# A small PSUM accumulator that rotates over four banks, and its copy moved from ScalarE to VectorE

## The chip, the cores and the metric

One Trainium2 chip, all 8 cores. Each core takes 8192 of the 65536 tokens (two sequences of 4096) and works alone. The time is that of the slowest core, in microseconds (us). TensorE is PE in the profile, ScalarE is ACT, VectorE is DVE, GpSimd is POOL, SyncE is SP.

## What is computed

```python
x = layernorm(x + attn(x))                      # q, k, v, o: 1024x1024, 16 heads of 64
x = layernorm(x + x @ W.T + b + (x @ V_r) @ C.T)  # W 1024x1024, rank 32 correction
# attn: blocks of 128 tokens; each sees itself (causal) and the block before it
```

The rank 32 correction is what the change touches: `x @ V_r` is 32 values per token, `C` brings them back to 1024.

## The kernel before

One turn of the main loop (`gi`) handles one block of 128 tokens; 64 blocks per core and two turns to drain. It is a software pipeline of three depths: in turn `gi` the attention of block `gi`, the output projection and first layernorm of block `gi-1`, and the feed-forward of block `gi-2`. Four turns make a stage (`wt_ = gi % 4`, 16 stages). A stage's first turn begins with the Q, K and V projections of its four blocks (lines 645 and 666). Its input, `xfm`, is written in the stage before: in turn `wt_` = 2 POOL casts (line 597), and SP issues 32 transposing DMAs (line 604).

The order on PE within a turn is fixed by the order in which the code emits:

1. `post_A1`, `post_X`: 16 transposes (lines 377, 408); at `wt_` = 0 then the projections.
2. Scores (line 708), eight groups g = 0 to 7, four small matmuls each, into PSUM bank `ps[g % 4]`. ACT takes the exponential of each bank (line 729; line 723 with half the columns in the first block of a sequence). Group g+4 waits for the exponential of group g.
3. `post_XR` (line 425): eight matmuls 32 x 128 into columns 128 to 255 of `ps[0]`, then a copy of those 32 x 128 values to `xr` in SBUF (line 431).
4. `post_A2` (line 394): 16 matmuls of 512 columns, `p0` and `p1`.
5. Row sums of the exponentials (line 765), after DVE has masked all eight groups in one operation (line 746).
6. DVE: reciprocal (773), then `post_B1` (453) reads `p0` and `p1`; PE goes on with `post_CORR` (474, reads `xr`), the attention output (809) and `post_C1` (487), 16 matmuls of 512 columns.

After that the layernorms run on ACT and DVE. Each engine's queue is in order. A wait is derived from a record for each buffer (`Res`): the writer of a bank waits for the bank's last readers, whatever columns they used. Each DVE, ACT and POOL operation also waits for the one before it on its engine.

Of the kernel before, what the change touches and what calls it, by code (L numbers as in the profile page):

```python
# [10 lines left out]
AF = mybir.ActivationFunctionType  # L11
# [92 lines left out]
def build_program(n_windows=64):  # L104
# [22 lines left out]
    kb = KB()  # L127
# [9 lines left out]
    vr = S("vr", [128, NCH, 32], BF16)  # L137
# [31 lines left out]
    x2fm = S("x2fm", [128, 2, NCH, W], BF16)  # L169
    xr = S("xr", [32, 128], BF16)  # L170
# [7 lines left out]
    ps = [P(f"ps{i}", [128, 512], F32) for i in range(4)]  # L178
# [15 lines left out]
    R = {name: Res() for name in  # L194
         ["xb0", "xb1", "xb2", "xb3", "xfm", "qfm", "kfm", "kprev", "v",
          "vprev", "ao", "aofm", "r16", "y1", "y2",
          "x2_0", "x2_1", "x2b_0", "x2b_1", "x2fm_0", "x2fm_1", "xr",
          "u0", "u1", "p0", "p1", "stgA", "stgB", "stgC",
          "cols1", "cols2", "ident", "m01", "ones"]}
# [8 lines left out]
    with ctx:  # L208
        t = kb.emit("gp", lambda e: e.memset(ident[:], 0.0), inc="gp")
        t = kb.emit("gp", lambda e: e.affine_select(  # L210
            out=ident[:], in_=ident[:], compare_op=ALU.not_equal, fill=1.0,
            base=0, pattern=[[-1, 128]], channel_multiplier=1),
            waits=[t], inc="gp")
# [3 lines left out]
            out=m01[:], in_=m01[:], compare_op=ALU.is_gt, fill=1.0,  # L217
            base=0, pattern=[[-1, 128]], channel_multiplier=1),
            waits=[t], inc="gp")
# [36 lines left out]
        for oc in range(NCH):  # L256
            buf, res = stg[i % 2]
            tok = kb.emit("sy", lambda e, s=wf_h[oc * 128:(oc + 1) * 128, :], b=buf:
                          e.dma_start(out=b[:], in_=s), waits=res.wr(),
                          inc=f"di{i % 2}", n=16)  # L260
            res.did_wr(tok)
            tok = kb.emit("ve", lambda e, b=buf: e.tensor_copy(out=xb[:, 0, :], in_=b[:]),
                          waits=res.rd() + R["xb0"].wr(), inc="ve")
# [3 lines left out]
            fns = [  # L267
                (lambda e, ci=ci, pb=p0bf: e.transpose(
                    pb[0:128, ci * 128:(ci + 1) * 128],
                    xb[:, 0, ci * 128:(ci + 1) * 128], ident[:]))  # L270
                for ci in range(NCH)]
            tok = kb.group("pe", fns,
                           waits=R["xb0"].rd() + R["ident"].rd() + R["p0"].wr(),
                           inc="pe")
            R["xb0"].did_rd(tok)
            R["p0"].did_wr(tok)
            tok = kb.emit("ac", lambda e, oc=oc, pb=p0bf: e.activation(
                wt[:, :, oc * 128:(oc + 1) * 128],
                pb[0:128, 0:1024].rearrange("p (c f) -> p c f", c=NCH), AF.Copy),
                waits=R["p0"].rd(), inc="ac")  # L280
# [3 lines left out]
        for oc in range(NCH):  # L284
            buf, res = stg[i % 2]
            tok = kb.emit("sy", lambda e, s=cm_h[oc * 128:(oc + 1) * 128, :], b=buf:
                          e.dma_start(out=b[:, 0:32], in_=s), waits=res.wr(),
                          inc=f"di{i % 2}", n=16)
            res.did_wr(tok)
            tok = kb.emit("ve", lambda e, b=buf: e.tensor_copy(  # L290
                out=xb[:, 0, 0:32], in_=b[:, 0:32]),
                waits=res.rd() + R["xb0"].wr(), inc="ve")
# [3 lines left out]
            tok = kb.emit("pe", lambda e, pb=p1bf: e.transpose(  # L296
                pb[0:32, 0:128], xb[:, 0, 0:32], ident[:]),
                waits=R["xb0"].rd() + R["ident"].rd() + R["p1"].wr(), inc="pe")
            R["xb0"].did_rd(tok)
            R["p1"].did_wr(tok)  # L300
            tok = kb.emit("ac", lambda e, oc=oc, pb=p1bf: e.activation(
                ct[:, oc * 128:(oc + 1) * 128], pb[0:32, 0:128], AF.Copy),
                waits=R["p1"].rd(), inc="ac")
# [3 lines left out]
        for src_h, dst in [(bq_h, bqc), (bk_h, bkc), (bv_h, bvc)]:  # L307
            for c in range(NCH):
                tok = kb.emit("sy", lambda e, s=src_h[c * 128:(c + 1) * 128], d=dst, c_=c:
                              e.dma_start(out=d[:, c_:c_ + 1],  # L310
                                          in_=s.rearrange("(p o) -> p o", o=1)),
                              inc="dc", n=16)
                w_toks.append(tok)
        tok = kb.emit("sy", lambda e: e.dma_start(out=bo_row, in_=bo_h.rearrange("(o f) -> o f", o=1)), inc="dc", n=16)
        w_toks.append(tok)
        tok = kb.emit("sy", lambda e: e.dma_start(out=bf_row, in_=bf_h.rearrange("(o f) -> o f", o=1)), inc="dc", n=16)
# [3 lines left out]
                          waits=[("dc", rows_di)], inc="ve")  # L320
        for half in range(2):
            bank = p0 if half == 0 else p1
            bres = R["p0"] if half == 0 else R["p1"]
            fns = [
                (lambda e, ci=ci, b=bank, h=half: e.matmul(
                    b[0:1, 0:512], bvb[:, ci:ci + 1],
                    wo[:, ci, h * 512:(h + 1) * 512],
                    start=(ci == 0), stop=(ci == NCH - 1)))
                for ci in range(NCH)]
            tok = kb.group("pe", fns,  # L330
                           waits=[bvb_tok] + w_toks[24:32] + bres.wr(), inc="pe")
            bres.did_wr(tok)
            tok = kb.emit("ve", lambda e, b=bank, h=half: e.tensor_tensor(
                out=bo_row[0:1, h * 512:(h + 1) * 512], in0=b[0:1, 0:512],
                in1=bo_row[0:1, h * 512:(h + 1) * 512], op=ALU.add),
                waits=bres.rd() + [("dc", rows_di)], inc="ve")
            bres.did_rd(tok)
            kb.emit("ve", lambda e, h=half: e.tensor_copy(
                out=bcomb[:, h * 512:(h + 1) * 512],
                in_=bo_row[0:1, h * 512:(h + 1) * 512]), inc="ve")  # L340
        bffn_tok = kb.emit("ve", lambda e: e.tensor_copy(out=bffn[:], in_=bf_row),
                           waits=[("dc", rows_di)], inc="ve")
        for row_bf, bc in [(bcomb, bcomb_bc), (bffn, bffn_bc)]:
            for half in range(2):
                bank = p0 if half == 0 else p1
                bres = R["p0"] if half == 0 else R["p1"]
                tok = kb.emit("pe", lambda e, b=bank, h=half, rb=row_bf: e.matmul(
                    b[:], ones_r[:], rb[:, h * 512:(h + 1) * 512],
                    start=True, stop=True),
                    waits=[("ve", kb.cnt["ve"])] + bres.wr() + R["ones"].rd(),  # L350
                    inc="pe")
                bres.did_wr(tok)
                tok = kb.emit("ve", lambda e, b=bank, h=half, d=bc: e.tensor_copy(
                    out=d[:, h * 512:(h + 1) * 512], in_=b[:]),
                    waits=bres.rd(), inc="ve")
# [64 lines left out]

        def post_XR(gi):
            pw = gi % 2
            x2fm_r = R[f"x2fm_{pw}"]
            s0res = R["s0"]
            fns = [(lambda e, ci=ci, pw=pw: e.matmul(  # L425
                ps[0][0:32, 128:256], vr[:, ci, :], x2fm[:, pw, ci, :],
                start=(ci == 0), stop=(ci == NCH - 1))) for ci in range(NCH)]
            tok = kb.group("pe", fns, waits=x2fm_r.rd() + s0res.wr(), inc="pe")
            x2fm_r.did_rd(tok)
            s0res.did_wr(tok)  # L430
            tok = kb.emit("ac", lambda e: e.activation(
                xr[:], ps[0][0:32, 128:256], AF.Copy),
                waits=s0res.rd() + R["xr"].wr(), inc="ac")
            s0res.did_rd(tok)
            R["xr"].did_wr(tok)

# [175 lines left out]
        for gi in (range(NW + 2) if PHASE >= 1 else []):  # L612
# [12 lines left out]
            if att and wt_ == 0:  # L625
                if st == 0:
                    cast_xb(0)
                if st > 0:
                    tok = kb.emit("gp", lambda e: e.tensor_copy(
                        out=kprev[:], in_=kfm[:, :, 3 * W:4 * W]),  # L630
                        waits=R["kfm"].wr() + R["kprev"].wr(), inc="gp")
                    R["kprev"].did_wr(tok)
                    R["kfm"].did_rd(tok)
                    tok = kb.emit("gp", lambda e: e.tensor_copy(
                        out=vprev[:], in_=v_sb[:, 3, :]),
                        waits=R["v"].wr() + R["vprev"].wr(), inc="gp")
# [3 lines left out]
                for dst, wmat, bias, dres in [(qfm, wq, bqc, R["qfm"]),  # L640
                                              (kfm, wk, bkc, R["kfm"])]:
                    for co in range(NCH):
                        bank = p0 if co % 2 == 0 else p1
                        bres = R["p0"] if co % 2 == 0 else R["p1"]
                        fns = [(lambda e, ci=ci, b=bank, co=co, wm=wmat: e.matmul(  # L645
                            b[:], wm[:, ci, co * 128:(co + 1) * 128],
                            xfm[:, ci, :], start=(ci == 0), stop=(ci == NCH - 1)))
                            for ci in range(NCH)]
                        tok = kb.group("pe", fns,
                                       waits=R["xfm"].rd() + bres.wr()  # L650
                                       + (setup_done if gi == 0 else []), inc="pe")
                        R["xfm"].did_rd(tok)
                        bres.did_wr(tok)
                        tok = kb.emit("ac", lambda e, b=bank, co=co, d=dst, bi=bias:
                                      e.activation(d[:, co, :], b[:], AF.Identity,  # L655
                                                   bias=bi[:, co:co + 1]),
                                      waits=bres.rd()
                                      + (dres.wr() if co == 0 else []), inc="ac")
# [3 lines left out]
                for half in range(2):  # L662
                    for tc in range(STW):
                        bank = p0 if (tc % 2) == 0 else p1
                        bres = R["p0"] if (tc % 2) == 0 else R["p1"]
                        fns = [(lambda e, ci=ci, b=bank, tc=tc, h=half: e.matmul(  # L666
                            b[:], xfm[:, ci, tc * W:(tc + 1) * W],
                            wv[:, ci, h * 512:(h + 1) * 512],
                            start=(ci == 0), stop=(ci == NCH - 1)))
                            for ci in range(NCH)]  # L670
                        tok = kb.group("pe", fns, waits=R["xfm"].rd() + bres.wr(),
                                       inc="pe")
# [5 lines left out]
                                      waits=bres.rd()  # L678
# [232 lines left out]
```

How the kernel before makes its waits and increments, by code:

```python
        def run(engine_obj, eng_name):  # L845
            for fn, ws, inc_sem, inc_n in kb.ops[eng_name]:
                for sname, val in ws:
                    engine_obj.wait_ge(sems[sname], val)
                inst = fn(engine_obj)
                if inc_sem:
                    inst.then_inc(sems[inc_sem], inc_n)
```

## Time and profile before

| | |
|---|---|
| time, median of 3 runs | 2503.31 us (2503.11 to 2504.72) |
| profiled execution, its own time | 2506.27 us |
| its span on the slowest core (core 6) | 2504.7 us |
| spans of the eight cores | 2476.7 to 2504.7 us |
| PE busy | 1778.1 us, 71% |
| ACT busy | 1048.0 us, 42% |
| DVE busy | 594.1 us, 24% |
| mean granted TensorE clock | 0.84 of full |

No engine is busy throughout. The span is set by a chain that goes from engine to engine, so what counts is which wait ends last in each stretch of a turn.

### The profile page before, as it was taken

Reading aid. Unit: us, or ns where it says so; the run is one execution under the profiler, and the core shown is the slowest. Engines: PE = TensorE matmul, PEld = TensorE weight load, DVE = VectorE, ACT = ScalarE, POOL = GpSimd, SP = SyncE. Lnnn points to the kernel's source line nnn. Section 1 sums busy time; section 2 is a strip of 40 time slices with the busy share of each in tenths; the row PEclk is TensorE's granted clock in tenths of the full one; section 3 lists DMA queues with packets and bytes.
Section 4 is the critical chain, followed back from the end, with each engine's and each line's share of the span. In section 5 each row is a group of like instructions: output and inputs, shape, how many; then the busy total and the mean of one; then the engine's idle time right before and its main releaser. Section 6 shows DMA issues by size and latency. Waiting matters only on the chain.

```text
span 2504.7 us, 37321 instructions; the slowest of 8 cores (2476.7 to 2504.7 us)
## 1 busy us (share of the span) xinstructions
PE 1778.1 (71%) x12733; PEld 907.3 (36%) x12924; DVE 594.1 (24%) x1582; ACT 1048.0 (42%) x1701; POOL 419.6 (17%) x297
## 2 busy tenths in 40 slices
PE   0117786877869687776878687786868777787875
PEld 0003443333434333343443333343433334344332
DVE  1110304132130313223130313213031322313032
ACT  1202435354443534444443435344353444444343
POOL 0010212112020312103021211202031210302112
PEclk9978697888879797887979788787979888797987
DMA  6521010102011110202011010201111020201000
GB/s 178 160 49 37 24 46 25 61 18 68 10 43 34 37 49 21 65 10 76 9 31 46 24 62 18 68 9 38 39 36 50 21 65 10 76 9 30 13 18 34
DMA packets 111296, 107.62 MB, mean 43 GB/s; under 512 B 89602, under 2 KB 89602, under 8 KB 111108
## 3 DMA queue, kind: packets, MB, share of 16 engines
q1 hardware_dynamic: 101892, 71.66, 10.0%
q0 software_dynamic: 9216, 33.56, 3.4%
q8 instruction: 106, 1.74, 0.3%
q14 instruction: 82, 0.67, 0.1%
HBM read 54.81 MB, written 33.55 MB: 35 GB/s over the span
## 4 chain that ended last, share of the span: by engine, by line
PE 44%; SPq 26%; ACT 9%; DMA 7%; DVE 5%; issue 5%; POOL 4%; ACTq 0%; DVEq 0%; POOLq 0%
SPq L604 25%; PE p L645 19%; PE p L666 9%; PE p L394 6%; PE p L487 6%; ACT ep L729 4%; DMA xfm<-xb 2%; DVE y L453 2%; ACT aofm L543 2%; ACT outb L580 2%; PE ps L425 1%; POOL y L440 1%; POOL y L498 1%; PE u L809 1%; DVE y L513 1%
## 5 line engine op out<-in xcount | busy, mean ns | idle before, releaser
L543 ACT ACTIVATE aofm<-y 128x1024 bf16<-128x1024 f32 x128 | 135.3, 1057 | 552.2 <-DVE y L453 402.3
L746 DVE TENSOR_TENSOR ep<-ep,m 128x2048 bf16<-128x2048 bf16 x64 | 88.0, 1374 | 1158.1 <-ACT ep L729 1020.9
L645 PE MATMUL p<-xfm,wq 128*128 128x512 bf16 x1007 | 252.3, 415 | 146.5 <-DMA xfm<-xb 145.7
L525 POOL DMA_DIRECT2D out<-outb x64 | 36.7, 573 | 1782.8 <-DVE x2fm L414 1654.9
L729 ACT ACTIVATE ep<-ps 128x512 bf16<-128x512 f32 x496 | 296.1, 597 | 83.0 <-PE ps L708 8.4
L708 PE MATMUL ps<-qfm,kfm 64*128 64x128 bf16 x1792 | 172.4, 253 | 221.4 <-ACT ep L729 217.8
L487 PE MATMUL p<-wt,x2fm 128*128 128x512 bf16 x961 | 311.9, 496 | 6.0 <-issue 2.7
L394 PE MATMUL p<-wo,aofm 128*128 128x512 bf16 x960 | 291.6, 470 | 20.5 <-issue 20.5
L666 PE MATMUL p<-wv,xfm 128*128 128x512 bf16 x1008 | 222.8, 379 | 0.8
L645 PE MATMUL p<-xfm,wk 128*128 128x512 bf16 x993 | 222.0, 379 | 1.6
L645 PEld LDWEIGHTS p<-xfm,wq 128*128 128x128 bf16 x1024 | 106.2, 105 | 287.8 <-issue 189.6
L655 ACT ACTIVATE qfm<-p,bqc 128x512 bf16<-128x512 f32 x128 | 87.9, 687 | 291.6 <-PE p L645 291.6
L708 PEld LDWEIGHTS ps<-qfm,kfm 64*128 64x128 bf16 x1792 | 106.9, 107 | 270.1 <-issue 265.3
L487 PEld LDWEIGHTS p<-wt,x2fm 128*128 128x128 bf16 x1024 | 120.3, 122 | 179.1 <-issue 128.3
L394 PEld LDWEIGHTS p<-wo,aofm 128*128 128x128 bf16 x1024 | 115.4, 118 | 181.7 <-issue 124.7
L440 POOL TENSOR_TENSOR y<-x_sb,bcomb_bc 128x1024 f32<-128x1024 f32 x64 | 136.4, 2131 | 111.4 <-ACT x L580 106.8
L666 PEld LDWEIGHTS p<-wv,xfm 128*128 128x128 bf16 x1024 | 100.1, 98 | 120.9
L645 PEld LDWEIGHTS p<-xfm,wk 128*128 128x128 bf16 x1024 | 100.1, 98 | 120.9
L655 ACT ACTIVATE kfm<-p,bkc 128x512 bf16<-128x512 f32 x128 | 87.9, 687 | 133.1 <-PE p L645 133.1
L498 POOL TENSOR_TENSOR y<-x,bffn_bc 128x1024 f32<-128x1024 f32 x64 | 135.8, 2121 | 13.5 <-POOL y L440 13.4
L676 ACT CAST v_sb<-p 128x512 bf16<-128x512 f32 x128 | 74.9, 585 | 144.7 <-PE p L666 143.3
L474 PE MATMUL p<-ct,xr 32*128 32x512 bf16 x128 | 50.2, 394 | 113.0 <-DVE y L453 112.5
(81 smaller groups left out, 1643.9 us busy)
## 6 DMA issues: line engine op xcount, KB each, us to landing
x_sb<-x SPq DMA_DIRECT2D x16, 2048.0 KB, 7.9
out<-outb POOLq DMA_DIRECT2D x64, 512.0 KB, 3.0
xfm<-xb SPq DMA_TRANSPOSE x512, 2.3
y<-Wq SPq DMA_DIRECT2D x8, 512.0 KB, 4.6
y<-Wk SPq DMA_DIRECT2D x8, 512.0 KB, 4.6
y<-Wv SPq DMA_DIRECT2D x8, 512.0 KB, 4.4
y<-Wo SPq DMA_DIRECT2D x8, 512.0 KB, 4.3
y<-Wf SPq DMA_DIRECT2D x8, 512.0 KB, 4.4
```

The lines of the kernel that those rows point to most:

```text
L394: fns = [(lambda e, ci=ci, b=bank, h=half: e.matmul(b[:], aofm[:, ci, :], wo[:, ci, h * 512:(h + 1) * 512], start=(ci == 0), stop=(ci == N ...
L440: tok = kb.emit("gp", lambda e, w_=wt_, p_=par: e.tensor_tensor(out=y1[:], in0=x_sb[:, p_, w_, :], in1=bcomb_bc[:], op=ALU.add), waits=R[" ...
L487: fns = [(lambda e, ci=ci, b=bank, h=half, pw=pw: e.matmul(b[:], x2fm[:, pw, ci, :], wt[:, ci, h * 512:(h + 1) * 512], start=False, stop=( ...
L498: tok = kb.emit("gp", lambda e, pw=pw: e.tensor_tensor(out=y2[:], in0=x2[:, pw, :], in1=bffn_bc[:], op=ALU.add), waits=R["y2"].wr() + R[f" ...
L543: tok = kb.emit("ac", lambda e: e.activation(aofm[:].rearrange("p c f -> p (c f)"), ybuf[:], AF.Square, accum_out=cols[:, C_VAR:C_VAR + 1] ...
L604: tok = kb.emit("sy", lambda e, w2=w2, c=c: e.dma_start_transpose(xfm[:, c, w2 * W:(w2 + 1) * W], xb[:, w2, c * 128:(c + 1) * 128]), waits ...
L645: fns = [(lambda e, ci=ci, b=bank, co=co, wm=wmat: e.matmul(b[:], wm[:, ci, co * 128:(co + 1) * 128], xfm[:, ci, :], start=(ci == 0), stop ...
L655: e.activation(d[:, co, :], b[:], AF.Identity, bias=bi[:, co:co + 1]),
L666: fns = [(lambda e, ci=ci, b=bank, tc=tc, h=half: e.matmul(b[:], xfm[:, ci, tc * W:(tc + 1) * W], wv[:, ci, h * 512:(h + 1) * 512], start= ...
L708: e.matmul(b[:, r:r + 128], ks, qs, start=True, stop=True))
L729: tok = kb.emit("ac", lambda e, b=bank, g=g: e.activation(ep[:, g, :], b[:], AF.Exp, scale=0.125), waits=bres.rd() + eres.wr(), inc="ac")
L746: tok = kb.emit("ve", lambda e, epc=ep_cur: e.tensor_tensor(out=epc, in0=epc, in1=m01[:].unsqueeze(1).broadcast_to([128, 16, 128]), op=ALU ...
```

## The change

`post_XR` no longer uses `ps[0]` in each turn: block `gi` uses `ps[gi % 4]`, so its matmuls wait for the exponential that read that bank last. The copy of the 32 x 128 result to `xr` is a VectorE `tensor_copy` and no longer a ScalarE activation. The place of both in the order of emission is the same.

```diff
         def post_XR(gi):
             pw = gi % 2
+            bi = gi % 4
             x2fm_r = R[f"x2fm_{pw}"]
-            s0res = R["s0"]
-            fns = [(lambda e, ci=ci, pw=pw: e.matmul(
-                ps[0][0:32, 128:256], vr[:, ci, :], x2fm[:, pw, ci, :],
+            s0res = R[f"s{bi}"]
+            fns = [(lambda e, ci=ci, pw=pw, bi=bi: e.matmul(
+                ps[bi][0:32, 128:256], vr[:, ci, :], x2fm[:, pw, ci, :],
                 start=(ci == 0), stop=(ci == NCH - 1))) for ci in range(NCH)]
             tok = kb.group("pe", fns, waits=x2fm_r.rd() + s0res.wr(), inc="pe")
             x2fm_r.did_rd(tok)
             s0res.did_wr(tok)
-            tok = kb.emit("ac", lambda e: e.activation(
-                xr[:], ps[0][0:32, 128:256], AF.Copy),
-                waits=s0res.rd() + R["xr"].wr(), inc="ac")
+            tok = kb.emit("ve", lambda e, bi=bi: e.tensor_copy(
+                out=xr[:], in_=ps[bi][0:32, 128:256]),
+                waits=s0res.rd() + R["xr"].wr(), inc="ve")
```

## Rows read from the trace of the kernel before

**Rows 1.** The page's chain that ended last: shares of the span.

```profile
PE 44%; SPq 26%; ACT 9%; DMA 7%; DVE 5%; issue 5%; POOL 4%; ACTq 0%; DVEq 0%; POOLq 0%
```

**Rows 2.** The way into the next stage: POOL's first cast, SP's transposes.

```profile
1135.58 1.04 POOL L597 CAST xb<-x_sb 128x1024 bf16<-128x1024 f32 x1 [0.25 <-POOL y L498]
1136.81 42.23 SPq L604 DMA_TRANSPOSE xfm<-xb  x32
```

**Rows 3.** PE's start of a stage: the stage after that one, and the shortest wait.

```profile
1181.51 1.01 PE L645 MATMUL p<-xfm,wq 128*128 128x512 bf16 x2 [7.99 <-DMA xfm<-xb]
320.71 1.55 PE L645 MATMUL p<-xfm,wq 128*128 128x512 bf16 x4 [3.94 <-DMA xfm<-xb]
```

**Rows 4.** PE in one turn (gi 25): start, us, operations, [idle before, releaser].

```profile
1106.64 0.58 PE L708 MATMUL ps<-qfm,kfm 64*128 64x128 bf16 x4 [4.13 <-ACT ep L729]
...
1109.16 0.58 PE L708 MATMUL ps<-qfm,kfm 64*128 64x128 bf16 x4 [0.16 <-ACT ep L729]
1109.90 1.01 PE L425 MATMUL ps<-x2fm,vr 128*32 128x128 bf16 x8 [0.16 <-ACT ep L729]
1111.24 4.25 PE L394 MATMUL p<-wo,aofm 128*128 128x512 bf16 x15 [0.33 <-issue]
1115.33 0.94 PE L765 MATMUL u<-ones_c,ep 128*128 128x1 bf16 x32
1117.66 0.37 PE L474 MATMUL p<-ct,xr 32*128 32x512 bf16 x1 [1.38 <-DVE y L453]
```

**Rows 5.** Waits of the whole run: for whom, us, times, longest.

```profile
PE ps L425 <- ACT ep L729: 12.5, 61, 0.4
```

**Rows 6.** DVE in turn gi 25.

```profile
1112.09 1.23 DVE L746 TENSOR_TENSOR ep<-ep,m 128x2048 bf16<-128x2048 bf16 x1 [5.99 <-ACT ep L729]
1116.38 0.26 DVE L773 RECIPROCAL r<-u 128x16 f32<-128x16 f32 x1 [3.07 <-PE u L765]
```

**Rows 7.** ACT: all eight exponentials of gi 24, then the end of gi 25's and what follows.

```profile
1082.15 5.80 ACT L729 ACTIVATE ep<-ps 128x512 bf16<-128x512 f32 x8
1107.67 4.32 ACT L729 ACTIVATE ep<-ps 128x512 bf16<-128x512 f32 x6 [0.42 <-ACT ep L729]
1112.13 0.27 ACT L431 ACTIVATE xr<-ps 32x128 bf16<-32x128 f32 x1
1118.47 1.06 ACT L543 ACTIVATE aofm<-y 128x1024 bf16<-128x1024 f32 x1 [6.07 <-DVE y L453]
```

**Rows 8.** Groups of instructions: count, busy us, mean ns, idle before.

```profile
L729 ACT ACTIVATE ep<-ps 128x512 bf16<-128x512 f32 x496 | 296.1, 597 | 83.0 <-PE ps L708 8.4 <-ACT ep L729 2.6 <-ACT outb L580 0.9
...
L431 ACT ACTIVATE xr<-ps 32x128 bf16<-32x128 f32 x64 | 17.0, 266 | 11.9 <-PE ps L425 2.3 <-ACT ep L729 0.8
...
L290 DVE CAST xb<-y 128x32 bf16<-128x32 f32 x8 | 1.5, 181 | 7.6 <-DMA y<-Cm 3.9 <-PE p L296 2.4 <-PE p L268 1.4
L353 DVE CAST bffn_bc<-p 128x512 bf16<-128x512 f32 x2 | 1.4, 692 | 1.7 <-PE p L347 1.7
```

**Rows 9.** ACT in the first block of the second sequence (gi 32).

```profile
1368.81 4.09 ACT L723 ACTIVATE ep<-ps 128x256 bf16<-128x256 f32 x8
```

**Rows 10.** Core 6 by stretches: length, then PE busy (x), PEld, DVE, ACT, POOL, granted clock, DMA.

```profile
1105.90:1112.90 7.00, 5.00 (x28) 2.88 (x30) 1.01 (x2) 5.04 (x9) 4.83 (x3) 0.52 0.20 78
1113.00:1119.80 6.80, 4.98 (x78) 3.10 (x78) 2.52 (x10) 1.15 (x2) 0.00 (x0) 1.00 0.00 0
```

**Rows 11.** Core 1, PE, turns gi 27 to 30: lines 394 and 487 of each.

```profile
1150.67 4.81 PE L394 MATMUL p<-wo,aofm 128*128 128x512 bf16 x16
1159.69 5.30 PE L487 MATMUL p<-wt,x2fm 128*128 128x512 bf16 x16
1221.47 5.25 PE L394 MATMUL p<-wo,aofm 128*128 128x512 bf16 x16
1231.02 3.62 PE L487 MATMUL p<-wt,x2fm 128*128 128x512 bf16 x16
1244.44 5.70 PE L394 MATMUL p<-wo,aofm 128*128 128x512 bf16 x16
1254.36 3.62 PE L487 MATMUL p<-wt,x2fm 128*128 128x512 bf16 x16
1267.78 5.98 PE L394 MATMUL p<-wo,aofm 128*128 128x512 bf16 x16
1278.93 5.53 PE L487 MATMUL p<-wt,x2fm 128*128 128x512 bf16 x16
```

**Rows 12.** Spans and mean granted clock of two cores.

```profile
core 1: 2476.7 us, clock 0.843
...
core 6: 2504.7 us, clock 0.842
```

## The prediction

> **What bounds the kernel now.** I read the page's chain first, then the timeline of each engine over one stage, then the groups by line and the other cores. The chain [rows 1] goes through no single engine: 44% PE, 26% SP's queue, and pieces of ACT, DVE, DMA and POOL. Drawn over one stage it reads: PE does the projections, then turns `wt_` 0 and 1 whole; in turn 2 the chain leaves PE for POOL's cast, runs down SP's 32 transposes, and comes back to PE at the next stage's first matmul. The rows for that: cast at 1135.58, transposes issued from 1136.81 for 42.23 us [rows 2], PE's next stage at 1181.51 after 7.99 us of idle [rows 3]. So what PE, ACT and DVE lose in turns 0, 1 and the start of turn 2 moves the cast and with it everything. What they lose later in turn 2 and in turn 3 goes into the idle before the next stage, 7.99 us here and 3.94 us in the stage where it is shortest [rows 3].
>
> Inside a turn, look at the score stretch [rows 4]. PE is fed by ACT there: each group of four score matmuls starts 0.16 us after the last one's end, released by an exponential. The XR group (line 425) also starts on such a release, at 1109.90, and the 16 projection matmuls of line 394 follow it. It waits for the exponential of g = 4, the last reader of `ps[0]`; this is a wait of 0.2 us at most turns (12.5 us in 61 times) [rows 5]. From there on PE works through to the row sums (15 of the 16 records of line 394 are in the trace, the 0.33 us ahead of them is the missing one), and DVE, ACT and the second half of the turn hang on that: the reciprocal at 1116.38 was released by PE [rows 6], line 453 released line 474 [rows 4]. A delay of XR is thus a delay of the turn, at the full rate.
>
> **The change, part by part.**
>
> *The bank.* Exponentials follow each other at a fixed distance: eight in 5.80 us, one of 0.597 us, so (5.80 - 0.60) / 7 = 0.743 us [rows 7, 8]. Bank `ps[bi]` was last read by exponential g = 4 + bi. XR of block `gi-2` runs in turn `gi`, so bi = (gi - 2) % 4: turn `wt_` = 0 has bi 2, turn 1 has bi 3, turn 2 has bi 0, turn 3 has bi 1. XR's start moves by bi x 0.743 us:
>
> - turn 0: 1.49 us, on the chain
> - turn 1: 2.23 us, on the chain (XR at about 1112.1 in place of 1109.90, after the last exponential, which ended at 1111.99 [rows 7])
> - turn 2: nothing
> - turn 3: 0.74 us, into the idle before the next stage (at least 3.94 us [rows 3]), so nothing, except in the last stage, where no stage follows and it counts
>
> Stage 0 has no XR in turns 0 and 1. That leaves 15 stages. Fourteen turns 0 give 14 x 1.49 = 20.8; the one at gi 32 has shorter exponentials, eight in 4.09 us, about 0.53 apart [rows 9], so 1.06. Turn 1: 15 x 2.23 = 33.4. Last stage's turn 3: 0.7. Together 56.0 us. Queued behind XR on PE are line 394, the row sums, 474, 809 and 487, so the whole rest of the turn; ACT and DVE wait for them already, and POOL and SP's queue behind those.
>
> Could the wait be argued away, since XR uses other columns than what is read last? No: the kernel's record is by bank, and the columns 128 to 255 are among those that the exponential reads.
>
> *The copy leaves ACT.* It takes 0.266 us 64 times [rows 8]. It ran right behind the last exponential, at 1112.13, and after it ACT was idle for 6.07 us until line 453 was done [rows 7]. So leaving out 0.27 us gains nothing; 6 us of idle cover it.
>
> *The copy on DVE.* No row has this shape there. A cast of 128x32 takes 0.18 us, one of 128x512 out of PSUM 0.69 us [rows 8]; the result lies between, and I take 0.27, what ACT needed. It stands in DVE's queue ahead of the mask (line 746), so the mask now also waits for XR. In turn 1: XR ends at 1110.91 + 2.23 = 1113.14, copy done by about 1113.5 (1113.9 at 0.69), mask of 1.23 us done by 1114.8 to 1115.2. The row sums that need it start after line 394, at 1115.33 + 2.23 = 1117.56 [rows 4, 6]. At least 2.3 us of line 394's matmuls cover it: nothing. If that cover were gone, each us that it was short by would be a us in each such turn. `xr` itself is needed only at 1117.66 + 2.23. In turns with bi 0 and 1 the copy lies inside DVE's idle of 5.99 us.
>
> *The granted clock.* It stood at 0.52, which is the 1.2 GHz level, through the score stretch and the start of line 394, and at 1.00 (2.4 GHz) right after [rows 10]; PE had been idle for 4.13 us before that stretch. So 16 matmuls of line 394 take 4.81 us, with some at either level. The added idle comes between the scores and line 394, and I can't tell from its place when the clock will rise. Core 1 shows what other phases do to the same work [rows 11]. Its regular turn has 4.81 + 5.30 = 10.11 us for lines 394 and 487. The three that follow have 5.25 + 3.62 = 8.87, 5.70 + 3.62 = 9.32 and 5.98 + 5.53 = 11.51. Against 10.11 that is -1.24, -0.79 and +1.40. For 30 delayed turns the ends are -37 and +42 us. The added idle makes the late start of line 394 likely, 5.98; for line 487 I take 3.62 and 5.30 in equal parts, 4.46. The sum is 10.44, +0.33 a turn, 30 x 0.33 = +10 us. That phase alone is worth tens of us is also seen in the cores: 2476.7 and 2504.7 us for the same instructions at the same mean clock [rows 12].
>
> (The Trainium skill, TensorE: Matmul & The Clock Gate, section HAM oscillation, says that pauses in PE's work put the clock back to the low level again and again, and that each loop pass pays for the rise anew. It speaks against this change. The trace agrees that each turn pays; taken at the upper end of these rows it is the rival of the clock below, and without the clock the sum is 56.)
>
> **Sum.** 56 + 10 = 66 us. On the profiled execution's 2506.3 us that is 2572; the median of the runs shown is 3 us below it, so 2569 on that scale.
>
> **The rivals.**
>
> - *The clock takes more.* Every delayed turn goes like the worst row of core 1, +1.40: 56 + 42 = 98, 2601 us. For it: the pause before line 394 gets longer in just these turns. Against: in two of core 1's three odd turns line 487 gave back 1.68 us.
> - *The clock gives back.* Every delayed turn goes like the best, -1.24: 56 - 37 = 19, 2522 us. For it: a regular turn as core 6 has it is not the cheapest. Against: that best turn was entered from the projections at the full clock, which turn 1 isn't.
> - *The wait is hidden.* If something else released line 394 as late as the last exponential, or if it were turns 2 and 3 that got the long waits, nothing would be seen: 2503. Against: line 394 follows XR with nothing else between [rows 4].
> - *Faster: ACT's queue was the limit.* If the copy stood between the exponentials and the next operation on the chain, its removal would give 0.27 and the distance of 0.15 to the next operation (0.743 - 0.597), 64 x 0.42 = 27 us, and 2476 if the bank costs nothing. It decides only if ACT's idle before line 543 is near nothing, and it is 6.07 us [rows 7].
> - *The mask becomes late.* DVE's copy would have to take over 2.5 us; at 3 us, 30 turns lose about another 15 to 20: 2585 to 2590.
>
> **Chances and range.** The forecast, 56 us with a clock term between -20 and +28, that is 2539 to 2587: 0.72. More from the clock, up to 2601: 0.12. The clock gives back more: 0.09. Hidden: 0.03. ACT's relief: 0.02. The mask: 0.02. The range goes from 2530 to 2596, which takes in most of both clock cases. No change can be told from a gain or loss of 0.2% (5 us) here. Slower is the forecast, both clock cases and the mask, 0.94 with a little taken off for what I don't see; same 0.03; faster 0.03.
>
> **What the changed profile would show.** XR's wait for the exponential grows from 12.5 us to about 12.5 + 16 x (1.49 + 2.23 + 0.74), some 80 us. XR starts 0.15 us after exponential g = 7 in each turn `wt_` = 1, and at its old place in turn 2. The score stretches keep 0.743 us. Stages get 3.7 us longer, up to 5 with the clock. PE's idle before a stage stays near 8 us, less 0.7. The mask runs after a DVE copy of 0.2 to 0.4 us and nobody waits for it. The prediction is wrong if line 394 starts no later than before in turns 0 and 1, if the idle before the stages shrinks by what the turns lose, or if lines 394 and 487 together change by more than 1 us a turn.

## The result, and the profile after

The changed kernel takes 2560.95 us, the one before 2505.02 us (medians of ten runs each); the ratio is 1.0221, 95% interval 1.021 to 1.0231. That is 55 us slower (53 to 58); the forecast was 66 us, 2569. The spans of its eight cores go from 2529.6 to 2562.0 us (before: 2476.7 to 2504.7). In some executions of any of these kernels half of the cores show a lower granted clock and the time is longer; every ratio here compares executions without that.

A line was added above, so the numbers of the changed kernel's lines are one higher from there on: 426 for 425, 488 for 487, 730 for 729, 747 for 746. Lines 377 to 414 keep theirs.

The waits of the whole run, for whom, then us, times, longest:

```profile
DVE xr L432 <- PE ps L426: 1057.9, 64, 55.7
PE p L646 <- DMA xfm<-xb: 128.2, 13, 35.8
PE ps L426 <- ACT ep L730: 80.1, 61, 2.4
DVE ep L747 <- DVE xr L432: 7.9, 46, 0.2
```

The third row answers to [rows 5]: XR's wait for an exponential went from 12.5 to 80.1 us, longest 0.4 to 2.4. The first and last say that DVE's copy always waits for XR, and that in 46 turns the mask waits for the copy.

The timelines of core 0, the slowest, columns as in [rows 4]. PE in a turn `wt_` = 0 (gi 24):

```profile
1099.65 1.01 PE L426 MATMUL ps<-x2fm,vr 128*32 128x128 bf16 x8 [1.85 <-ACT ep L730]
1100.99 5.62 PE L394 MATMUL p<-wo,aofm 128*128 128x512 bf16 x15 [0.33 <-issue]
1106.45 0.94 PE L766 MATMUL u<-ones_c,ep 128*128 128x1 bf16 x32
```

DVE in the same turn:

```profile
1100.77 0.28 DVE L432 CAST xr<-ps 32x128 bf16<-32x128 f32 x1 [55.70 <-PE ps L426]
1101.22 1.23 DVE L747 TENSOR_TENSOR ep<-ep,m 128x2048 bf16<-128x2048 bf16 x1 [0.17 <-DVE xr L432]
```

PE in the turn after (`wt_` = 1, gi 25):

```profile
1125.16 0.58 PE L709 MATMUL ps<-qfm,kfm 64*128 64x128 bf16 x4 [0.16 <-ACT ep L730]
1128.14 1.01 PE L426 MATMUL ps<-x2fm,vr 128*32 128x128 bf16 x8 [2.40 <-ACT ep L730]
```

ACT in that turn:

```profile
1122.19 5.81 ACT L730 ACTIVATE ep<-ps 128x512 bf16<-128x512 f32 x8
1137.48 1.06 ACT L544 ACTIVATE aofm<-y 128x1024 bf16<-128x1024 f32 x1 [9.49 <-DVE y L454]
```

See three things. The eight exponentials still take 5.81 us: 0.743 apart, as in [rows 7]. XR starts at 1128.14, that is 0.14 us after the last of them has ended (1122.19 + 5.81), and its idle of 2.40 us is 2.24 above the usual 0.16; in turn 0 it is 1.85, or 1.49 above the 0.36 that XR's idle has in the same turn of the kernel before. And DVE's copy takes 0.28 us, after which the mask is done at 1102.45, four microseconds before the row sums of line 766 start.

### The profile page after: what moved, and what is told of

Read it like the earlier page. It is cut to its first block, busy times and chain, and to the rows that moved or that the text cites. A ratio compares the mean times of both kernels' runs of the same rounds, so it can differ in the third digit from the quotient of the medians.

```text
span 2562.0 us, 37258 instructions; the slowest of 8 cores (2529.6 to 2562.0 us)
## 1 busy us (share of the span) xinstructions
PE 1776.4 (69%) x12733; PEld 913.2 (36%) x12924; DVE 613.5 (24%) x1646; ACT 1031.4 (40%) x1637; POOL 419.5 (16%) x297
## 4 chain that ended last, share of the span: by engine, by line
PE 44%; SPq 21%; ACT 13%; DVE 7%; issue 6%; DMA 6%; POOL 3%; ACTq 1%; DVEq 0%; POOLq 0%
SPq L605 20%; PE p L646 18%; PE p L667 9%; PE p L394 8%; ACT ep L730 6%; PE p L488 5%; ACT aofm L544 3%; DVE y L454 2%; ACT outb L581 2%; PE ps L426 2%; DVE y L514 1%; DMA xfm<-xb 1%; PE u L810 1%; PE u L766 1%; POOL y L441 1%
## 5 line engine op out<-in xcount | busy, mean ns | idle before, releaser
L394 PE MATMUL p<-wo,aofm 128*128 128x512 bf16 x960 | 324.8, 512 | 20.8 <-issue 20.8
L432 DVE CAST xr<-ps 32x128 bf16<-32x128 f32 x64 | 17.8, 279 | 1057.9 <-PE ps L426 1057.9
L488 PE MATMUL p<-wt,x2fm 128*128 128x512 bf16 x961 | 263.2, 434 | 7.5 <-issue 5.5
L394 PEld LDWEIGHTS p<-wo,aofm 128*128 128x128 bf16 x1024 | 124.1, 127 | 207.0 <-issue 168.7
L488 PEld LDWEIGHTS p<-wt,x2fm 128*128 128x128 bf16 x1024 | 108.4, 110 | 144.6 <-issue 67.7
```

Source lines behind the costliest of these rows:

```text
L394: fns = [(lambda e, ci=ci, b=bank, h=half: e.matmul(b[:], aofm[:, ci, :], wo[:, ci, h * 512:(h + 1) * 512], start=(ci == 0), stop=(ci == N ...
L488: fns = [(lambda e, ci=ci, b=bank, h=half, pw=pw: e.matmul(b[:], x2fm[:, pw, ci, :], wt[:, ci, h * 512:(h + 1) * 512], start=False, stop=( ...
```

## The experiments

All are made from the changed or the earlier kernel by a few lines. Besides the ratio of the times I use one length read from each trace: from PE's first matmul of a stage's Q projection to POOL's first cast for the stage after (line 597 or 598), mean over stages 1 to 14 and the eight cores. It contains turns 0 and 1 and the start of turn 2, which is the part of a stage that the prediction puts on the chain. Before it is 97.32 us, after 101.32. It is taken over all records of each trace, as are the other means over cores below; no single view prints them. The column "us" is the ratio less one, times 2505. "Waits" is what the prediction's count gives for it, with the shorter exponentials of gi 32 spread over the 14 stages. "Rest" is what the waits leave over.

| kernel | ratio (95%) | us | stretch, change | waits | rest |
|---|---|---|---|---|---|
| changed | 1.0221 (1.021 to 1.0231) | +55 | +4.00 | +3.69 | +0.31 |
| rotation, copy on ACT | 1.0181 (1.0106 to 1.0256) | +45 | +3.50 | +3.69 | -0.19 |
| copy on DVE alone | 0.9961 (0.9918 to 1.0004) | -10 | -0.01 | 0 | -0.01 |
| shifted rotation | 1.0034 (1.0023 to 1.0046) | +9 | +0.97 | +0.74 | +0.23 |
| always bank 3 | 1.0225 (1.0163 to 1.0287) | +56 | +4.22 | +4.42 | -0.20 |
| turn 1 alone | 1.006 (1.0038 to 1.0082) | +15 | +1.46 | +2.23 | -0.77 |
| turn 0 alone | 1.0151 (1.0124 to 1.0178) | +38 | +3.05 | +1.46 | +1.59 |
| own bank u1 | 0.9913 (0.9895 to 0.9932) | -22 | -0.50 | -0.52 | +0.02 |
| u1, XR early | 0.9807 (0.9785 to 0.9828) | -48 | -2.81 | -2.40 | -0.41 |
| u1, XR early, copy on ACT | 0.9841 (0.9817 to 0.9865) | -40 | -2.12 | -1.56 | -0.56 |

**The two halves of the change apart.** First the rotation with the copy left on ScalarE:

```diff
-            tok = kb.emit("ve", lambda e, bi=bi: e.tensor_copy(
-                out=xr[:], in_=ps[bi][0:32, 128:256]),
-                waits=s0res.rd() + R["xr"].wr(), inc="ve")
+            tok = kb.emit("ac", lambda e, bi=bi: e.activation(
+                xr[:], ps[bi][0:32, 128:256], AF.Copy),
+                waits=s0res.rd() + R["xr"].wr(), inc="ac")
```

> The bank rotates as in the changed kernel; the copy to xr stays on ScalarE. If the XR group's wait for the exponential is the whole cause, this is as slow as the changed kernel: 56 us over the one before, 2561 (2555 to 2568). Rival (the copy on VectorE makes the mask late and costs part of it): 10 us or more faster than the changed kernel, 2551 or less. Rival (the copy's removal from ScalarE gained something): slower than the changed kernel, by up to 64 x 0.42 = 27 us.

The ratio is 1.0181, that is 2550 us: below the range of the waits' theory (2555 to 2568), and where the rival of the late mask was to lie. But the interval is wide, 2532 to 2569, and takes in both. In the changed kernel's trace nothing waits for the mask in turns 0 and 1 (over all cores it is done at least 2.4 us ahead of the row sums), so it isn't that rival. The XR waits are the changed kernel's:

```profile
PE ps L426 <- ACT ep L730: 79.4, 61, 2.7
```

The times alone don't exclude that the copy's place is worth up to 29 us. The stretch narrows it: 3.50 of the 4.00 us are there with the copy on ScalarE. The 0.50 us that are left, 7 us in 14 stages, stay unexplained; 0.36 of them lie between a stage's first projection and XR of its turn 0, and XR waits there as in the changed kernel. Then the copy alone:

```diff
-            bi = gi % 4
+            bi = 0
```

> Always bank 0 as before; only the copy goes to VectorE. Waits theory: no change, 2505 within 5 us, since 6 us of idle follow the copy on ScalarE and 2 us of matmuls cover it on VectorE. Rival (ScalarE was relieved): up to 27 us faster, 2478. Rival (VectorE's queue is hurt): slower by more than 5 us.

Ratio 0.9961, 10 us faster with an interval that just includes 1. By the times alone this is outside the 5 us that were allowed, but in the stretch it is 97.31 against 97.32 us, and the mean span over the eight cores is 2488.0 against 2489.6. The rotation makes the loss. Moving the copy alone does nothing that can be seen; with the rotation it leaves open the 7 us above.

**Where the waits lie.** The same rotation, shifted by two:

```diff
-            bi = gi % 4
+            bi = (gi + 2) % 4
```

> As the changed kernel, but the rotation is shifted by two, so turn wt_ = 0, 1, 2, 3 of each stage has bank 0, 1, 2, 3. The added waits per stage are as long in all (4.46 us), but 3.71 of them now fall in turns 2 and 3. Theory of the hidden turns: only turn 1 counts, 15 x 0.74 = 11, and the last stage's turns 2 and 3, 3.7: +15 us, 2520 (2510 to 2530), and the idle before each stage's first projection shrinks from about 8 to 4.3 us. Rival (each wait counts wherever it lies): about 67 us, 2572. Rival (the rotation itself costs, as by the clock's phase): near 2561 as the changed kernel.

Its first measurement was 1.0007 (0.9966 to 1.0048), so it was measured again:

> The shifted rotation once more, as its first measurement had an interval of 0.8%. Theory of the hidden turns: +15 us by the waits, with what the clock gave back in other runs +2 to +15, ratio 1.001 to 1.006. Rival (waits in turns 2 and 3 count): ratio 1.02 or more.

Now 1.0034 (1.0023 to 1.0046), 9 us. Its waits, on its slowest core:

```profile
PE ps L426 <- ACT ep L730: 83.9, 61, 2.7
PE p L646 <- DMA xfm<-xb: 73.9, 11, 35.4
PE p L646 <- DVE x2fm L414: 8.5, 2, 4.4
PE p L646 <- DVE cols L554: 5.4, 3, 1.9
```

The kernel before has, in place of the last three:

```profile
PE p L645 <- DMA xfm<-xb: 145.7, 16, 37.0
```

XR waits 83.9 us here, more than in the changed kernel, and the kernel is 9 us slower and not 55. The other rows show where the rest went: PE's idle before the projections of stages 1 to 15. Before it is 145.7 - 37.0 (stage 0) = 108.7 us. Here it is 73.9 - 35.4 = 38.5 us that the transposes ended, and 13.9 more in five stages in which DVE was the last: 52 us. So 56 us of cover are gone, and the waits added to turns 2 and 3 are 15 x 3.71 = 56. As a mean over the eight cores the idle went from 96.7 to 44.0 us. The same waits, moved by two turns, cost next to nothing; but in the stages where DVE was the last the cover was used up.

**Every turn with the longest wait.**

```diff
-            bi = gi % 4
+            bi = 3
```

> XR always in bank 3, so it waits for the last exponential in each turn. Theory: 2.23 us in each turn 0 and 1, 30 turns less one shorter, 66 us, and 4.5 in the last stage: +71 us, 2576 (2565 to 2590); PE's idle before a stage shrinks by up to 4.5 us. Rival (a wait in turns 2 and 3 counts as well): 64 turns nearly, 138 us, 2640. Rival (the clock pays some of a longer wait back): under 2560.

```profile
PE ps L426 <- ACT ep L730: 149.6, 61, 2.9
```

Ratio 1.0225, 56 us (41 to 72): 15 below the count, inside the range given (60 to 85) only by its interval, and at the edge of what the rival of the clock says. XR waits 149.6 us in all. The spread of the times is as large as what is missing, but the mean span over the cores says much the same (+58.7 us), and the traces show where it is. The stretch gives 0.20 us a stage less than the count, 3 us in 14. The way from the cast to the next stage's first projection gives 7: it is 44.80 us and not 45.29, as the last transposes land 2.38 us after the last is issued and not 2.92 (mean over cores and stages). The start, up to stage 1, is 4 us shorter than in the one trace of the kernel before. Why the transposes land sooner was not tested.

**One turn of the stage at a time.**

```diff
-            bi = gi % 4
+            bi = 3 if (gi + 2) % 4 == 1 else 0
```

> Bank 3 in the turns wt_ = 1 alone, bank 0 elsewhere. Theory: 15 x 2.23 = 33 us at full rate, 2538; with what the other runs gave back by the clock (up to 12 us) 2525 to 2540. Rival (a long wait is mostly paid back by the clock in this turn): under 2515.

```diff
-            bi = gi % 4
+            bi = 2 if (gi + 2) % 4 == 0 else 0
```

> Bank 2 in the turns wt_ = 0 alone, bank 0 elsewhere. Theory: 14 x 1.49 + 1.06 = 22 us, 2527 (2515 to 2535). If the parts add, this and the run with turn 1 alone make 55 with the last stage's 0.7. Rival (the clock adds in turn 0, which is entered at the full clock, and gives back in turn 1): over 2540 here and under 2520 there.

Both times miss the range of the theory and are about what the second text's rival of the clock says: 2543 us against "over 2540", and 2520, at the edge of "under 2520". (The rival of the first text, under 2515, asked for more than came.) The longer wait, 2.23 us in turn 1, costs 15 us (10 to 21) where 33 were counted; the shorter one, 1.49 in turn 0, costs 38 (31 to 45) where 22 were counted. With the 0.7 of the last stage the two make 54 us, near the changed kernel's 55. Lines 394 and 487 (488 here) show how, on core 1. Turn 1 alone, gi 29:

```profile
1252.85 1.01 PE L426 MATMUL ps<-x2fm,vr 128*32 128x128 bf16 x8 [2.39 <-ACT ep L730]
1253.80 5.40 PE L394 MATMUL p<-wo,aofm 128*128 128x512 bf16 x16
1263.41 3.62 PE L488 MATMUL p<-wt,x2fm 128*128 128x512 bf16 x16
```

Line 394 takes 5.40 us, longer than the regular 4.81 [rows 11]: more of it runs at the low clock. But line 488 takes 3.62 and not 5.30, so the turn comes out 1.1 us shorter than a regular one (9.02 against 10.11). Turn 0 alone, gi 24 and the turn that follows:

```profile
1090.10 1.01 PE L426 MATMUL ps<-x2fm,vr 128*32 128x128 bf16 x8 [1.85 <-ACT ep L730]
1091.04 5.69 PE L394 MATMUL p<-wo,aofm 128*128 128x512 bf16 x16
1100.94 3.62 PE L488 MATMUL p<-wt,x2fm 128*128 128x512 bf16 x16
1113.41 1.01 PE L426 MATMUL ps<-x2fm,vr 128*32 128x128 bf16 x8 [0.16 <-ACT ep L730]
1114.36 5.97 PE L394 MATMUL p<-wo,aofm 128*128 128x512 bf16 x16
1125.51 5.53 PE L488 MATMUL p<-wt,x2fm 128*128 128x512 bf16 x16
```

Here the delayed turn itself is cheap (9.31) and the next one, whose XR waits 0.16 us as ever, is dear: 5.97 + 5.53 = 11.50. From XR's start to the end of line 487, as a mean of the eight cores over all turns from gi 4 on, turns 0 and 1 take 14.51 and 15.55 us before, 14.60 and 14.46 with turn 1 alone, 14.99 and 16.41 with turn 0 alone, and 15.80 and 14.29 in the changed kernel. So against before, both turns together, it is -1.00 in the first, +1.34 in the second, and +0.03 in the changed kernel. The sum of the two would be +0.34. Turn by turn they don't add up: with turn 0 alone most of the loss falls in the turn after (+0.48 and +0.86), in the changed kernel it falls in turn 0 itself (+1.29), and turn 1 gives it back (-1.26).

The two long lines alone, 394 and 487, in the same mean:

| kernel | turn 0 | turn 1 |
|---|---|---|
| before | 9.39 | 10.02 |
| changed | 10.12 | 8.98 |
| turn 1 alone | 9.41 | 9.12 |
| turn 0 alone | 9.56 | 10.52 |
| u1, XR early | 8.83 | 9.05 |

Before the change turn 0 is already the cheaper one.

The granted clock goes with the short line 488. Core 1 of the changed kernel in a turn 1 (gi 29), columns as in [rows 10]:

```profile
1266.90:1270.00 3.10, 3.10 (x14) 1.52 (x15) 1.50 (x2) 0.00 (x0) 0.00 (x0) 0.50 0.00 0
1270.20:1273.20 3.00, 3.00 (x17) 1.28 (x16) 0.00 (x0) 0.00 (x0) 0.00 (x0) 0.79 0.00 0
1273.50:1277.20 3.70, 1.88 (x47) 1.30 (x45) 2.13 (x8) 1.01 (x2) 0.00 (x0) 1.00 0.02 4
1277.40:1281.00 3.60, 3.60 (x26) 1.71 (x23) 2.19 (x5) 2.71 (x4) 0.00 (x0) 1.00 0.00 0
```

Core 1 of the kernel before in such a turn (gi 25):

```profile
1102.20:1105.10 2.90, 2.86 (x13) 1.50 (x14) 0.67 (x1) 2.06 (x4) 1.50 (x1) 0.50 0.03 6
1105.30:1107.90 2.60, 2.60 (x21) 1.30 (x20) 0.36 (x1) 0.00 (x0) 0.00 (x0) 1.00 0.00 0
1108.00:1111.80 3.80, 1.98 (x52) 1.40 (x48) 2.13 (x8) 0.98 (x2) 0.00 (x0) 1.00 0.00 0
1112.10:1115.10 3.00, 3.00 (x13) 1.08 (x10) 1.73 (x4) 2.18 (x4) 0.00 (x0) 0.51 0.00 0
```

Both turns have XR and the first of line 394 at 1.2 GHz (0.50), and a rise during line 394. Both have much the same pause of PE after the row sums, with PE busy for about half of a 3.7 us stretch. In the kernel before the clock falls after it, and line 487 starts at 0.51. In the changed kernel it stays at 1.00 through the pause and through line 488. That pause, with the work around it moved by two microseconds, is followed by a fall in one case and not in the other.

**Without the wait.** XR gets columns of a bank that no exponential reads, at the same place in the order:

```diff
-            s0res = R["s0"]
+            s0res = R["u1"]
...
-                ps[0][0:32, 128:256], vr[:, ci, :], x2fm[:, pw, ci, :],
+                u1[0:32, 128:256], vr[:, ci, :], x2fm[:, pw, ci, :],
```

(This edit is to the kernel before. The copy reads `u1` and is on VectorE, as in the changed kernel; line numbers are those of the kernel before.)

> XR writes the bank u1, whose last reader (line 383, the copy to aofm) is long done, so XR waits for no exponential; its place in the order and the copy on VectorE are as in the changed kernel. Theory: the 56 us of the change are gone and the wait that was there before too, 0.16 us in a turn 1 and 0.36 in a turn 0, 15 of each, 8 us: 2497 (2490 to 2505). Rival (something other than the wait for an exponential holds XR or line 394): near 2561.

Ratio 0.9913 (0.9895 to 0.9932): 22 us faster than before, 77 faster than the changed kernel. All that XR still waits for is its input, twice in the run:

```profile
PE u L425 <- DVE x2fm L414: 8.8, 2, 4.6
```

The stretch is shorter by 0.50 us, as the waits give (0.52), 8 us in all. The time was expected at 2490 to 2505 and came out at 2483, so 14 of the 22 us were not foreseen: the mean span over the cores is 14 us shorter (2475.7 against 2489.6), the slowest core 20 (2484.8 against 2504.7). The cores have come closer together; why was not tested.

**A version that beats both.** PE idles in the score stretch, so XR is issued there, before score group 4:

```diff
+                if g == 4 and gi - 2 >= 0:
+                    post_XR(gi - 2)
                 bank, bres = ps[g % 4], R[f"s{g % 4}"]
...
-            if gi - 2 >= 0 and PHASE >= 4:
+            if gi - 2 >= 0 and not att:
                 post_XR(gi - 2)
```

(The old call is kept only for the two turns that have no scores.)

> As the kernel with u1, and the XR group is issued between score groups 3 and 4, where PE waits for the first exponential anyway. Theory: XR's 0.94 us leave the path of each turn on top of the wait, 30 turns x (0.94 + 0.16 to 0.36), 33 to 39 us: 2468 (2455 to 2485), faster than both kernels. Rival (XR delays score group 4 so that ScalarE runs dry, or line 394 then starts earlier at the low clock and gives the gain back): within 10 us of the kernel before.

Ratio 0.9807 (0.9785 to 0.9828), 48 us faster than before, 2459 us; 33 to 39 were counted, and the time is inside the range. PE on its slowest core, gi 25:

```profile
1108.03 1.01 PE L425 MATMUL u<-x2fm,vr 128*32 128x128 bf16 x8 [4.02 <-DVE x2fm L414]
1108.97 0.79 PE L710 MATMUL ps<-qfm,kfm 64*128 64x128 bf16 x8
...
1111.18 6.24 PE L394 MATMUL p<-wo,aofm 128*128 128x512 bf16 x16
```

ACT there:

```profile
1107.69 5.81 ACT L731 ACTIVATE ep<-ps 128x512 bf16<-128x512 f32 x8
```

XR now waits for its input (line 414) during the time in which PE would wait anyway, ACT keeps its 5.81 us for eight exponentials, and line 394 starts 3.49 us after the first exponential does. As a mean over cores it is 3.28 us in turns 0 and 3.52 in turns 1, where the kernel before has 4.55 and 4.70: 1.27 and 1.18 us less, as counted (1.30 and 1.10). In the turn shown the clock takes something back: line 394 takes 6.24 us, and the granted clock is 0.50 for its first 4 us. That turn is not typical: in the mean over all turns lines 394 and 487 take less than before (table above), which is on the side of the 0.41 us a stage by which this kernel beats the count.

At last the same with the copy to `xr` left on ScalarE:

> The kernel with XR in u1 between score groups 3 and 4, but with the copy to xr on ScalarE, where it now stands between two exponentials. Theory: ScalarE sets the pace of the score stretch, so the copy costs 0.27 + 0.15 us in each turn 0 and 1, 30 x 0.42 = 13 us against the same kernel with the copy on VectorE (ratio 0.9807): ratio about 0.986, 2472. Rival (the copy still costs nothing on ScalarE): ratio 0.979 to 0.982. With the clock as it was seen in the turn experiments, 5 to 20 us either way can lie on top.

Ratio 0.9841 (0.9817 to 0.9865), 8 us slower than with the copy on VectorE (13 were expected), though the intervals overlap. The trace shows the price:

```profile
1112.08 2.83 ACT L731 ACTIVATE ep<-ps 128x512 bf16<-128x512 f32 x4
1115.06 0.27 ACT L431 ACTIVATE xr<-u 32x128 bf16<-32x128 f32 x1
1115.47 2.83 ACT L731 ACTIVATE ep<-ps 128x512 bf16<-128x512 f32 x4
```

From the first exponential's start to the last one's end it is now 6.22 us and not 5.81, 0.41 more; in the stretch, which has two such turns, it is 0.69. The move of the copy, which by itself was worth nothing that could be seen, has a value once XR is issued early.

## Why the prediction was right

- *The bank's wait*: right in place and size. 2.24 and 1.49 us were read for 2.23 and 1.49, 80.1 us of waits in all for "some 80" (the sum as it is written, with 16 stages, gives 83.9; turns 0 and 1 have an XR in 15, which gives 80.1). The last exponential, and no other operation, releases XR in turn 1.
- *Turns 0 and 1 count, 2 and 3 don't*: shown by the shifted rotation, +9 us for waits as long in all. It was not exact at the edge: the prediction let the idle before a stage stay near 8 us, less 0.7. In ten of core 0's fifteen later stages it did, but in the others it came to 0.0 (4.2 before), 2.5, 0.9, 6.7 and 2.4 us, and in the first three of these it wasn't the transposes that PE waited for last. There the end of turn 3 was on the path, and with it turn 3's wait. As a mean over the cores the idle of these stages shrank from 96.7 to 77.0 us, by 20 and not by 11; 56 would have been the sign of being wrong.
- *Both copies cost nothing*: right. DVE's took 0.28 us (0.27 assumed), the mask was ready 4.0 us ahead of the row sums in the turn shown and at least 2.4 in all turns 0 and 1. The copy alone gave 97.31 for 97.32 us in the stretch. Beside the rotation, 0.50 us a stage is left open, as said.
- *The clock*: the term of the sum that was off. +0.33 us was given for each of 30 turns, +10 us in all. In the stretch +0.31 per stage was left beside the waits, about 4 us over 14 stages, and from XR to the end of line 487 turns 0 and 1 together changed by +0.03. The step that failed is the treatment of both turns alike, from one base. Against before, the two turns together change by about -1.0 us per stage where turn 1 alone is delayed and by +1.3 where turn 0 alone is, and in this kernel it comes to nearly nothing. The base of 10.11 us for lines 394 and 487 is that of a turn 3 (gi 27); the turns that were delayed had 9.39 and 10.02, 9.70 in the mean. The forecast level of 10.44 was off too: it became 10.12 and 8.98, 9.55 in the mean. So +0.33 a turn was forecast and -0.15 came. That the two are so near is luck: the base was 0.41 too high, the level 0.89. One of the prediction's own signs of being wrong was a change of these lines by more than 1 us a turn: turn 0 has +0.73, but turn 1 has -1.04. And against "the clock gives back" it said that turn 1 isn't entered from the projections; it was just turn 1 that gave back. The bounds (-37 and +42 us) held for the changed kernel and for every variant.
- *The size as a whole*: 56 us of waits were counted and 55 measured; the forecast with its clock term was 66. That 56 and 55 are so near is in part chance. The mean span over the cores grew by 57.8 us (2489.6 to 2547.4), the slowest core's by 57.3. Within the mean a stage grew by 3.80 us, 53 in 14; the start, up to stage 1, came out 2 us shorter, and the last stage 7 us longer, where 4.5 were counted.

Left open: what decides whether the clock falls in a pause. Rows at either level were read, and no experiment changed the pause alone. That the clock makes the difference between the two turns rests on these rows and on the lengths of lines 394 and 487, not on a run in which the clock was held. Also open is why the last transposes land sooner where XR waits in turns 2 and 3, and where 14 us of the own bank's gain come from.

## What to carry to other kernels

In a kernel that keeps its waits by bank, the choice of a bank is the choice of what to wait for: whoever writes it waits for its last reader, whatever columns that one used. Rotating a small accumulator over banks that are in a rotation already puts it behind the latest reader in some turns (55 us slower here). A bank that lies idle at that time was better than bank 0, bank 3 or the rotation (22 us faster than bank 0), and an earlier place in the order better again (48 us). And before a wait is priced, look in which turn it falls: with 8 us of idle behind it, before the next stage, it cost next to nothing, and two turns earlier the same rotation cost 55 us.

## What was not expected of the hardware

A delay of 1.49 us cost 2.5 us a stage (38 us in 15), and one of 2.23 us only 1.0 (15 in 15); by the mean span over the cores it is 44 and 18 us. The TensorE clock was at 1.2 or 2.4 GHz for different parts of the same 32 matmuls: in the rows shown lines 394 and 487 together took 8.87 to 11.51 us for the same work. So here, where the clock fell and rose within a turn, the length of a wait in one turn did not give its price.
